# Moving the gate's input from ScalarE to VectorE, splitting the first V projection of a batch row by halves of the contraction, and respacing the experts' id scatter, in a two-layer attention and mixture-of-experts kernel

**Profile.** One profiled execution on the slowest core, in us unless ns is written; L12 is line 12 of the kernel. 1 busy time (PEld: TensorE's weight loads), 2 busy tenths in 40 slices (PEclk: granted clock), 3 DMA queues, 4 the chain that ended last, 5 costly groups with the idle time before them and its releaser, 6 DMA issues.

```text
span 2276.6 us, 38393 instructions
## 1 busy us (share of the span) xinstructions
PE 2119.6 (93%) x11652; PEld 1715.9 (75%) x11652; DVE 1529.5 (67%) x4317; ACT 1453.2 (64%) x3769; POOL 1288.0 (57%) x1450
## 2 busy tenths in 40 slices
PE   7999999999999999898997999999999999899992
PEld 6677777777777776677886788888888888677882
DVE  7767676767777767465775667576675666656665
ACT  5868686868777777443443767677676676634443
POOL 4755555555555555466654546666666655556661
PEclk9999999999999999999998999999999999999996
DMA  3320000000000000523341001010010000523326
GB/s 129 130 84 29 1 29 1 29 1 29 1 29 1 20 1 22 168 92 83 111 139 63 19 27 39 10 38 29 29 38 10 20 19 13 209 68 94 142 88 243
DMA packets 55141, 132.34 MB, mean 58 GB/s; under 512 B 12257, under 2 KB 30209, under 8 KB 53921
## 3 DMA queue, kind: packets, MB, share of 16 engines
q1 hardware_dynamic: 37216, 92.58, 11.0%
q0 software_dynamic: 17728, 37.32, 6.0%
HBM read 81.51 MB, written 48.35 MB: 57 GB/s over the span
## 4 chain that ended last, share of the span: by engine, by line
PE 70%; DVE 10%; ACT 6%; POOL 6%; issue 4%; DMA 3%; SPq 0%; another core or an unknown queue 0%; ACTq 0%; POOLq 0%; DVEq 0%
PE bank L1402 5%; PE bank L619 5%; PE bank L1422 5%; PE bank L641 5%; PE bank L2110 4%; PE bank L601 3%; PE bank L1387 3%; PE bank L1321 2%; PE bank L2084 2%; PE bank L1323 2%; PE bank L2085 2%; PE bank L2086 2%; PE bank L1322 2%; ACT P L763 2%; PE bank L586 2%
## 5 line engine op out<-in xcount | busy, mean ns | idle before, releaser
L1107 POOL TENSOR_TENSOR P<-P,rc 128x128 f32<-128x128 f32 (+3 forms) x512 | 355.3, 725 | 352.9 <-DVE rc L926 352.6
L918 DVE CUSTOM_DVE_ANT_0 P<-bank,tab 128x512 f32<-128x512 f32 (+3 forms) x512 | 241.3, 486 | 132.8 <-PE bank L587 129.1
L763 ACT ACTIVATE P<-P,mn 128x128 f32<-128x128 f32 (+3 forms) x512 | 281.6, 552 | 39.3 <-DVE mn L918 36.1
L774 ACT COPY PT<-bank 128x512 f32<-128x512 f32 (+1 forms) x384 | 193.7, 515 | 103.1 <-PE bank L601 95.7
L1892 POOL TENSOR_TENSOR rf<-rp 128x512 f32<-128x512 f32 x128 | 163.4, 1277 | 137.4 <-DVE rp L1719 135.7
L1899 POOL TENSOR_TENSOR q<-rf,q 128x512 fp32r<-128x512 f32 x128 | 163.1, 1296 | 137.9 <-ACT q L1522 137.7
L601 PE MATMUL bank<-cst,P 128*128 128x128 f32 x1280 | 207.7, 277 | 28.9 <-ACT PT L774 15.9
L2314 POOL DMA_INDIRECT yD<-Yf,place x142 | 138.9, 978 | 138.7 <-ACT Yf L2174 127.3
L2160 ACT ACTIVATE sgf<-glf 128x256 f32<-128x256 f32 x142 | 59.3, 418 | 232.9 <-DVE glf L2231 232.9
L586 PE MATMUL bank<-q 128*128 128x512 f32 (+3 forms) x512 | 184.7, 372 | 14.2 <-DVE mn L918 9.9
L601 PEld LDWEIGHTS bank<-cst,P 128*128 128x128 f32 x1280 | 152.7, 141 | 59.1 <-ACT PT L774 21.2
(11 more groups left out here) (230 smaller groups left out, 5993.2 us busy)
## 6 DMA issues: line engine op xcount, KB each, us to landing
hD<-hh SPq DMA_DIRECT2D x16, 512.0 KB, 2.6
W1lf<-w1lD SPq DMA_DIRECT2D x2, 4096.0 KB, 13.0
yg<-yD SPq DMA_DIRECT2D x14, 512.0 KB, 4.5
X<-in_x SPq DMA_DIRECT2D x8, 512.0 KB, 4.5
stage<-in_w SPq DMA_DIRECT2D x8, 512.0 KB, 3.5
w1hD<-W1A SPq DMA_DIRECT2D x8, 512.0 KB, 2.6
w1lD<-stage SPq DMA_DIRECT2D x8, 512.0 KB, 3.6
rD<-xn SPq DMA_DIRECT2D x8, 512.0 KB, 2.9
```

The costliest lines, as they stand in the source:

```text
L763: i = e.activation(ps, ps, ACT.Exp, bias=mn[:, pb, t:t + 1], scale=-1.0, accum_out=rs[:, pb, t:t + 1])
L774: e.copy(PT[:, h % 2, PTO[cs[0]]:PTO[cs[0]] + w], bank[4 + n % 2][:, 0:w]).then_inc(q.a_pt, 1)
L918: e.tensor_tensor_reduce(out=P[:, pb, OFF[t]:OFF[t] + w], in0=score(h, t), in1=tab[:, 512 - w:512], scale=-SLOPES[h % 16], scalar=3e38, op ...
L1107: i = e.tensor_tensor(ps, ps, rc[:, h % 3, t:t + 1].broadcast_to([128, w]), ALU.mult)
```

**Starting point.**

| what | before |
|---|---|
| median of 3 runs | 2280.12 us (2278.27 to 2281.94) |
| the profiled execution's own time | 2278.4 us |
| its span in the profile | 2276.6 us |
| TensorE matmul busy (PE) | 2119.6 us, 93% |
| VectorE busy (DVE) | 1529.5 us, 67% |
| ScalarE busy (ACT) | 1453.2 us, 64% |
| GpSimd busy (POOL) | 1288.0 us, 57% |
| mean granted TensorE clock | 0.98 |

**Computes.**

```python
x = x + attn_a(layernorm(x))   # 16 heads of 64, causal, ALiBi slopes, output bias
x = x + ffn(layernorm(x))
x = x + attn_b(layernorm(x))   # 8 heads of 128, causal, rotary positions
x = x + ffn(layernorm(x))      # the same weights as the first ffn

def ffn(x):                    # top 2 of 8 experts, 256 hidden units
    h = x * rsqrt(mean(x * x) + eps) * norm_w
    logits = h @ gate_w.T + gate_b
    vals, idx = top_k(logits, 2)
    y = swiglu(h @ mlp1_w[idx] + mlp1_b[idx]) @ mlp2_w[idx] + mlp2_b[idx]
    return x + sum(y * softmax(vals))    # x here is layernorm's result
```

**Modification.** Three groups of edits. In attention a, the gate's input `hh` is made by VectorE out of `X`, the mean and a combined factor, and no longer by ScalarE out of `xn`; GpSimd makes the factor with one more small multiplication. The second norm's `xn` is then made later, its statistics earlier, and the copies and the top-two pieces around them change places. In attention b, the first V projection of a batch row (`proj_v_first`) takes the first half of the contraction of two token tiles before it asks for the second half of the transposed input, and uses PSUM banks 7, 1, 0, 1. In the experts, the last row's `put_ids` are issued in 8 of 12 tiles and not in 8 in a row, the table is made four tiles later, and the fetch of the ids stands behind two more loads of the next layer's weights.

```diff
@@ -781,16 +783,6 @@
                             e.wait_ge(q.m_y, 2 * (u // 8))
                         e.copy(OT[:, u % 8], bank[6][:]).then_inc(q.a_o, 1)
 
-                    def gate_in(bt):
-                        e.wait_ge(q.v_xl, 4 * bt + 4)
-                        e.wait_ge(q.p_r2, 5 * bt + 5)
-                        if bt:
-                            e.wait_ge(q.d_h, 16 * bt)
-                            e.wait_ge(q.m_h, 2 * bt)
-                        for t in range(TT):
-                            i = e.activation(hh[:, t], xn[:, t], ACT.Copy, scale=r2[:, t:t + 1])
-                        i.then_inc(q.a_h, 1)
-
...
@@ -826,11 +818,11 @@
                             h = 2 * u + hl
                             copy_p(h, 0)
                             copy_p(h, 1)
-                            if p == 5 and hl == 0 and bt:
+                            copy_p(h, 2)
+                            if p == 5 and hl and bt:
                                 ratio(bt - 1)
-                            copy_p(h, 2)
-                            if p == 3 and hl == 0 and bt:
-                                gate_in(bt - 1)
+                            if p == 4 and hl and bt:
+                                gate_high(bt - 1, 1)
                             if h + 2 < 2 * NU:
                                 exps(h + 2)
                             if u + 2 + hl < NU:
@@ -839,10 +831,8 @@
                                 x_high(bt + 1, p - 1)
                             if p == 3 and bt and hl:
                                 gate_high(bt - 1, 0)
-                            if p == 4 and bt and hl == 0:
-                                gate_high(bt - 1, 1)
...
@@ -879,6 +869,19 @@
                         e.tensor_scalar(xn[:, t], X[:, bt % 3, t], mvs[:, w, t, 0:1], rstds[:, w, t:t + 1],
                                         ALU.subtract, ALU.mult).then_inc((q.v_xn, q.v_xl)[w], 1)
 
+
+                    def gate_in(bt, half):
+                        if half == 0:
+                            e.wait_ge(q.p_r2, 5 * bt + 5)
+                            if bt:
+                                e.wait_ge(q.d_h, 16 * bt)
+                                e.wait_ge(q.m_h, 2 * bt)
+                        for t in (2 * half, 2 * half + 1):
+                            i = e.tensor_scalar(hh[:, t], X[:, bt % 3, t], mvs[:, 1, t, 0:1], r2[:, t:t + 1], ALU.subtract,
+                                                ALU.mult)
+                        if half:
+                            i.then_inc(q.h_in, 1)
+
...
@@ -952,26 +955,27 @@
                         bt, p = divmod(u, 8)
                         at = 10 * p + s
                         if bt:
-                            if at in (15, 16, 17, 18):
-                                stats(1, bt - 1, at - 15)
-                            elif at == 19:
+                            if at in (12, 13, 14, 15):
+                                stats(1, bt - 1, at - 12)
+                            elif at == 16:
                                 gather_stats(1, bt - 1)
-                            elif at in (24, 25, 26, 27):
-                                normal(1, bt - 1, at - 24)
-                            elif at == 48:
-                                top_two(e, q, 0, bt - 1, lg, v8, i8, if8, dv)
-                            elif at == 49:
-                                top_two(e, q, 1, bt - 1, lg, v8, i8, if8, dv)
-                            elif at == 50:
-                                top_two(e, q, 2, bt - 1, lg, v8, i8, if8, dv)
-                            elif at == 51:
+                            elif at in (28, 29):
+                                gate_in(bt - 1, at - 28)
+                            elif at in (37, 38):
+                                normal(1, bt - 1, at - 37)
+                            elif at == 39:
+                                normal(1, bt - 1, 2)
+                                normal(1, bt - 1, 3)
+                            elif at in (48, 49, 50):
+                                top_two(e, q, at - 48, bt - 1, lg, v8, i8, if8, dv)
+                            elif at == 55:
                                 top_two(e, q, 3, bt - 1, lg, v8, i8, if8, dv)
-                            elif at == 53:
-                                top_two(e, q, 4, bt - 1, lg, v8, i8, if8, dv)
-                            elif at == 54:
+                            elif at == 57:
                                 route(e, q, 0, bt - 1, 0)
                             elif at == 58:
                                 route(e, q, 0, bt - 1, 1)
+                            elif at == 59:
+                                top_two(e, q, 4, bt - 1, lg, v8, i8, if8, dv)
                             elif at in (60, 61, 62):
                                 route(e, q, 0, bt - 1, at - 58)
                         if bt == NB - 1:
...
@@ -1116,12 +1120,16 @@
                         e.wait_ge(q.p_r2, 5 * bt + 2)
                         e.tensor_scalar(ss[:], ss[:], EPS, None, ALU.add).then_inc(q.p_r2, 1)
                         if bt:
-                            e.wait_ge(q.a_h, bt)
+                            e.wait_ge(q.h_in, bt)
                         e.wait_ge(q.p_r2, 5 * bt + 3)
-                        e.tensor_tensor(r2[:], ss[:], mhalf[:], ALU.pow).then_inc(q.p_r2, 2)
+                        e.tensor_tensor(r2[:], ss[:], mhalf[:], ALU.pow).then_inc(q.p_r2, 1)
+
+                        e.wait_ge(q.p_r2, 5 * bt + 4)
+                        e.tensor_tensor(r2[:], r2[:], rstds[:, 1], ALU.mult).then_inc(q.p_r2, 1)
 
                     def residual(bt):
-                        e.wait_ge(q.a_h, bt + 1)
+                        e.wait_ge(q.h_in, bt + 1)
+                        e.wait_ge(q.v_xl, 4 * bt + 4)
                         e.tensor_tensor(xn[:], X[:, bt % 3], xn[:], ALU.add).then_inc(q.p_xs, 1)
...
@@ -1144,7 +1152,7 @@
                                 gather(e, 0, q, a)
                         else:
                             scale(2 * u + 2)
-                        if p == 3 and bt:
+                        if p == 4 and bt:
                             residual(bt - 1)
...
@@ -1278,7 +1286,9 @@
 
 
                 def v_bank(g, t):
-                    return bank[t % 2] if g else bank[2 + t]
+                    if g == 0:
+                        return bank[2 + t]
+                    return bank[t % 2] if g % 2 else bank[(7, 1, 0, 1)[t]]
 
...
@@ -1343,8 +1353,27 @@
                             i = e.matmul(o, xTl[:, kc, ts], h, start=False, stop=kc == 1)
                         i.then_inc(q.m_v, 1)
 
+
+                    def proj_v_first(g):
+                        for kc, t in ((0, 0), (0, 1), (1, 0), (1, 1), (0, 2), (1, 2), (0, 3), (1, 3)):
+                            if t == 0:
+                                e.wait_ge(q.v_xT, turned(g // 2, kc))
+                            elif kc == 0 and t < 3:
+                                e.wait_ge(v_rp, 2 * (4 * g - 1) + 3 - t)
+                            elif kc == 0:
+                                e.wait_ge(a_v, 4 * g + 2)
+                            h, l = Wh[:, kc, 2048:2560], Wl[:, kc, 2048:2560]
+                            o, ts = v_bank(g, t)[:], slice(t * 128, (t + 1) * 128)
+                            e.matmul(o, xTh[:, kc, ts], h, start=kc == 0, stop=False)
+                            e.matmul(o, xTh[:, kc, ts], l, start=False, stop=False)
+                            i = e.matmul(o, xTl[:, kc, ts], h, start=False, stop=kc == 1)
+                            if kc:
+                                i.then_inc(q.m_v, 1)
+
                     def proj(u):
-                        if u % 4 == 0:
+                        if u % 8 == 0:
+                            proj_v_first(u // 4)
+                        elif u % 4 == 0:
                             for t in range(TT):
...
@@ -1469,6 +1498,8 @@
                                 e.wait_ge(q.v_lg, bt)
                                 if bt == NB - 1:
                                     e.wait_ge(r_st, 9)
+                                else:
+                                    e.wait_ge(a_v, 8 * bt + 9)
                                 rank(e, 1, bt - 1)
                             if p == 3 and bt:
...
@@ -2138,7 +2169,7 @@
                         elif a == 17:
                             e.wait_ge(r_op, 2 * (NB * ph + NB) - 1)
                             tally(e, ph, 1)
-                        elif a == 27:
+                        elif a == 31:
                             pick(e, ph, 1)
...
@@ -2256,6 +2287,9 @@
                         elif a == 3:
                             for t in range(TT):
                                 normal(1, BL, t)
+                        elif a == 4 and not last:
+                            gate_in(BL, 0)
+                            gate_in(BL, 1)
                         elif a in (9, 10, 11, 12):
...
@@ -2271,9 +2305,9 @@
```

(25 more changed lines are left out.)

**Estimate beforehand.** TensorE, busy 2119.6 of 2276.6 us, was taken as the bound, so only its idle time could be won. Attention a 10 us (10 plus 5 less 5), attention b 6 and experts 2 sum to 18 us: 2262 us, range 2246 to 2280.

**Effect.** The edit saved 1.4% of the run time.

| | before | after |
|---|---|---|
| median | 2279.19 us (2270.37 to 2281.94, 4 runs) | 2246.90 us (2244.57 to 2255.52, 4 runs) |
| ratio to before, with interval | | 0.9859 [0.9835, 0.9882] |
| profiled execution, span | 2276.6 us | 2243.4 us |

A forecast was written before the change was run, and what follows sets the result against it.

The forecast's parts named there:

- Relief of ScalarE in attention a: Attention a: less side work on ScalarE wins 10 of the 14.9 us TensorE waits for copies of P.
- The low part of x: Attention a: moving four normalisations from ahead of it wins 5 of TensorE's 8.2 us of waits for VectorE.
- The charge for VectorE's added work: Attention a: 28 more tensor_scalars, 17 us, may lengthen waits for maxima and GpSimd's scaling; 5 us charged.
- The experts: Experts: late gathers cost 7.9 us; spreading the id scatters saves some 2 us.
- Attention b: Attention b: waits for the second half of x, 7 times 1.1 us, lie behind six matmuls; 6 of 7.7 us go.
- The strongest way to be wrong: Attention a: maxima delayed 3 us beyond ScalarE's relief in 7 rows; 21 us lost, 8 won elsewhere, about 2293 us.

**Why the prediction was right in direction and too small.**

The forecast was 2262 us, a gain of 18 us, with the range 2246 to 2280; the kernel takes 2246.9 us, a gain of 32 us (ratio 0.9835 to 0.9882), at the edge of that range. The main cause was named: TensorE, busy 93% of the span, gets back the time in which it waited for other engines in attention a. That stretch went from 797.8 to 778.1 us, a gain of 19.7 us where the sum had 10. TensorE is as busy there as before (757.2 and 757.8 us), so what went is idle time: 40.6 us before, 20.3 after. The first experts gave 8.4 us where the sum had 2 for all experts, by a cause that it did not have. Kernels with the same code in attention a differed by at most 1.6 us there.

**Relief of ScalarE in attention a: right.** The forecast took 10 us off TensorE's 14.9 us of waits for the copies of P; 4.9 were left, 10.0 less. With the gate input alone put back on ScalarE (without its mean) this wait rose by 7.0 us and the stretch by 7.8; with only the copy of the turned gate input put back ahead of the copies of P, the wait rose by 3.7 and the stretch by 3.9. The mechanism shows in the kernel before at two places of one row. ScalarE's timeline (start, us) and then TensorE's:

```profile
312.62 1.71 ACT L791 ACTIVATE hh<-xn,r 128x256 f32<-128x256 f32 x4
...
329.24 0.58 ACT L800 COPY stage<-bank 128x512 f32<-128x512 f32 x1
329.72 0.59 ACT L774 COPY PT<-bank 128x512 f32<-128x512 f32 x1
```

```profile
318.25 0.44 PE L601 MATMUL bank<-cst,P 128*128 128x128 f32 x2 [0.97 <-ACT PT L774]
330.36 0.44 PE L601 MATMUL bank<-cst,P 128*128 128x128 f32 x2 [1.08 <-ACT PT L774]
```

Each such piece pushes what stands behind it on ScalarE, and one head later, or at once, TensorE stands at a copy that comes late. The Trainium skill says of ScalarE, VectorE and GpSimd that they "are strict FIFO" (Perfetto Trace Analysis, Tensor Engine Instruction); the trace agrees: the copy at L774 stands behind the piece at L800 and starts 0.48 us after it, without idle time of ScalarE in between.

**The low part of x: right, and larger.** TensorE waited 8.2 us for the low part of the transposed x, behind the four operations that make the second norm's `xn`. Five of 8.2 us were counted, all 8.2 went; with the four `xn` operations alone put back, the wait was 8.8 us and the stretch 9.1 us longer. The row of the same place in the kernel before:

```profile
306.05 0.60 DVE L879 TENSOR_SCALAR xn<-X,mv,rstd 128x256 f32<-128x256 f32 x1
306.57 0.68 DVE L884 TENSOR_TENSOR xTl<-bank,xTh 128x512 fp32r<-128x512 f32 x1
307.40 2.37 PE L619 MATMUL bank<-PT,V 128*64 128x512 f32 x16 [1.34 <-DVE xTl L884]
```

The move of the gate input and the later xn hang together: ScalarE read xn, so xn had to be early; VectorE reads X, and xn can wait. The three parts put back one at a time cost 7.8, 9.1 and 3.9 us, 20.8 together, against 19.7 gained, so the other moves in attention a have little left to explain.

**The charge for VectorE's added work: the wrong sign.** The forecast sized the new operations as 28 times the 0.60 us median of the old xn, some stretched to 2.7, and charged 5 us. They take 0.41 us, 0.406 to 0.414, none stretched, and VectorE's busy time in attention a rose by 5.1 us: 9.8 for the new operations, less 4.2 on `xn`, whose operations became shorter where they now stand. The waits for maxima and for GpSimd's scaling, which the charge was for, fell from 5.3 to 1.3 and from 9.6 to 4.3 us. In all three put-back runs they stayed low (0.9 to 1.3, and 4.7 to 6.1), so none of those parts made them fall by itself; the top-two pieces, the statistics and GpSimd's sum that also moved were not tried alone, and the cause of that fall is open. What the change gave back elsewhere is 4.8 us in six waits for `Ms`, the input of the ranks, which is now made three steps of VectorE later, and 2.1 us in two waits for Q's high part.

**The experts: the wrong cause and the wrong size.** Two us were counted for gathers that come earlier when the id scatters are spread. The first experts became 8.4 us shorter, for another reason: the fetch of the ids, which waits for every id scatter, no longer stands ahead of two weight loads in SyncE's order. That one edit on the kernel before took 9.0 us off the stretch and 7 us off the whole, with the id scatters left in a row; without it ScalarE waits 6.2 to 6.5 us for the load. TensorE paid twice there: it was busy for 15.96 of 20 us, with idle pieces of 1.43 us (for a gather) and 1.87 us (behind the load), and behind each of them the granted clock fell, to 0.54 (1064 to 1066 us) and 0.50 (1072 to 1074 us), which is the lower level of 1.2 GHz; over the 20 us it was 0.83, and single matmuls of 0.39 us took 0.63. With the fetch alone moved the granted clock was 1.00 there. The forecast read TensorE's list of waits, and there this stall is one entry of under 2 us with VectorE's name; that ScalarE stood 6.5 us at a DMA is in ScalarE's own list. Spreading the scatters shows no gain in time: with the fetch moved and the scatters in a row the first experts took 255.5 us, with both changed 256.1; the second experts, where no weight load stands behind the fetch, went from 258.2 to 256.7 us, and kernels of equal code differ by up to 6.4 us there. The waits for gathers, which it was meant for, are 6.7 to 7.9 us in the three kernels with the scatters in a row and 5.4 to 6.3 in the five with them spread, so the two us of waiting may be real; the spreading was not tried alone.

**Attention b: the waits right, the time about half.** TensorE waited 7 times 1.1 us for the second half of the transposed x, and six of these 7.7 us were counted. All of them went, and came back when the edit was undone. The stretch fell by only 3.6 us between the two profiles, and one wait for maxima there differs from run to run (1.8 to 3.1 us in four of the eight kernels, 4.1 to 4.8 in the others, with and without the edit). Among the four with the short wait the stretch is 774.0 and 774.5 us without the edit, 770.4 and 773.0 with it; among the others 779.5 and 779.7 against 774.8 and 776.3. So the edit is worth some 2.5 to 4 us of time, and what took the place of the rest of the 7.7 us is open.

**The strongest way to be wrong** was that VectorE's added work would delay the maxima by 3 us more per row than ScalarE's relief gives. TensorE waits 1.3 us for maxima in the whole of attention a, so it did not happen.

**What to carry to other kernels.**

When a saturated engine waits in small pieces, look at which side task stands ahead of the late producer in that producer's own order; moving 1.7 us of side work out of the way gave about 1 us per row here, while its new engine had room at a place where nobody stood behind it. Before sizing a stage by one engine's waits, read the wait lists of the others too: a single DMA issue that waits for data, ahead of loads that do not, cost 8 to 9 us and showed on TensorE under another engine's name. Price parts by stretches between common instructions, since with one copy put back the whole differed by 11 us where the stretch that was changed differed by 4, and two single waits in other stretches, of some 5 us each, came and went with no edit that explains them.

**What was not expected of the hardware.**

VectorE's normalisation of one 128x256 tile from SBUF takes 0.38 us at least and up to 2.71, and in the trace of the kernel before the long ones lie beside GpSimd's scaling. One of them, and the scaling (VectorE's timeline, then GpSimd's):

```profile
377.95 2.71 DVE L879 TENSOR_SCALAR xn<-X,mv,rstd 128x256 f32<-128x256 f32 x1
```

```profile
377.76 2.74 POOL L1107 TENSOR_TENSOR P<-P,rc 128x128 f32<-128x128 f32 x4
```

VectorE's operation starts 0.19 us into the four scalings and ends at 380.66 us, when they are over (380.50). The Trainium skill says (SBUF — State Buffer, Who interferes with whom) that VectorE in a two-port mode, which a `tensor_scalar` can enter, and GpSimd contend for a shared pair of SBUF ports: the one that issues first has the pair for its whole instruction, and the other is blocked. The trace agrees as to who waits, with 2.71 us; no row shows the mode, and here VectorE waited not for one instruction of GpSimd but for four in a row. So the place of such an operation sets its price: the gate input, put between two units ahead of GpSimd's next scaling, ran beside no scaling and never took more than 0.414 us.
